# Scatter waits and query rows in a one-core graph network kernel: when POOL waits for a landing, and what it issues in between

## What was changed

`scatter` waits for landings after every fourth tile only where the rows are wide and no function `between` is given. For source rows the waits are gone, and in the projection they are gone too; there POOL sends the query rows that are due before each four of edge scatters, and the last ones after all items. In attention the reloads of the two background slots move from quarters 2 and 6 to quarters 3 and 7.

```diff
-    def scatter(self, pool, j):
+    def scatter(self, pool, j, first, between=None):
         k, uses = self.ring(j)
...
         for t in range(self.TILES_AN_ITEM):
             if t == self.TILES_AN_ITEM // 2 and j + 1 < self.items:
                 self.join(pool, j + 1)
+            if t % 4 == 0 and between is not None:
+                between(2 * (j - first) + t // 4)
             n = self.first_tile(j) + t
             self.nc.gpsimd.indirect_dma_start(out=self.table, out_offset=bass.IndirectOffsetOnAxis(ap=self.place[:, n:n + 1], axis=0),
                                               in_=self.row[:, k, t, :], in_offset=None,
                                               bounds_check=EPAD - 1, oob_is_err=False).then_inc(self.scattered[k], 16)
-            if t % 4 == 3:
+            if t % 4 == 3 and not self.narrow and between is None:
                 pool.wait_ge(self.scattered[k], (uses * self.TILES_AN_ITEM + t + 1) * 16)
...
-    def scatter(self, pool):
+    def scatter(self, pool, between=None):
         for j in range(self.first, self.last):
-            self.rows.scatter(pool, j)
+            self.rows.scatter(pool, j, self.first, between)
+
+    def fours(self):
+
+        return 2 * (self.last - self.first)
...
             @block.gpsimd
             def _(pool):
-                share.scatter(pool)
-                for a in range(TILES):
+                def send(a):
                     pool.wait_ge(bank_free, a * 4 + 1 + 8)
                     q_stored.count(nc.gpsimd.indirect_dma_start(out=q_table, out_offset=bass.IndirectOffsetOnAxis(ap=windows.dense[:, a:a + 1], axis=0),
                                                  in_=out[0][:, a, :], in_offset=None,
                                                  bounds_check=NPAD - 1, oob_is_err=False))
+
+                sent = lambda n: max(n - 1, 0) * TILES // share.fours()
+
+                def between(n):
+
+                    for a in range(sent(n - 1), sent(n)):
+                        send(a)
+
+                share.scatter(pool, between)
+                for a in range(sent(share.fours() - 1), TILES):
+                    send(a)
                 share.finish(pool)
                 q_stored.wait(pool, TILES * 16)
...
-    A_BODY, SCATTERED, LOADED = 2, (0, 2, 4, 6, 8, 10, 12, 14, 16), {2: 0, 6: 1}
+    A_BODY, SCATTERED, LOADED = 2, (0, 2, 4, 6, 8, 10, 12, 14, 16), {3: 0, 7: 1}
```

More of the change, by code:

```diff
@@ L806, in _ @@
                 for j in range(share.first, share.first + ahead):
-                    share.rows.scatter(pool, j)
+                    share.rows.scatter(pool, j, share.first)
                 pool.wait_ge(placed, 1)
```

## The program it belongs to

```python
x = x + _L0_gnn_ref(_layernorm(x), edge_index, ...)
x = x + _L0_ffn_ref(_layernorm(x)[None], ...)[0]
x = x + _L1_gnn_ref(_layernorm(x), edge_index, edge_attr_256, ...)   # edge rows, ordered by dst
x = x + _L1_ffn_ref(_layernorm(x)[None], ...)[0]                     # 32 experts, one per node
x = x + _L2_gnn_ref(_layernorm(x), edge_attr_20, ..., edge_index)    # edge rows, ordered by src
...

def _L1_gnn_ref(x, edge_index, edge_attr, Wq, bq, Wk, bk, Wv, bv, We, Ws, bs):
    q, k, v = (x @ Wq + bq), (x @ Wk + bk), (x @ Wv + bv)      # each as (n, H, C)
    e = (edge_attr @ We).reshape(-1, H, C)
    alpha = jnp.sum(q[dst] * (k[src] + e), axis=-1) / jnp.sqrt(jnp.float32(C))
    ex = jnp.exp(alpha - segment_max(alpha, dst)[dst])
    out = segment_sum((v[src] + e) * (ex / segment_sum(ex, dst)[dst])[:, :, None], dst)
    return out.reshape(n, HC) + x @ Ws + bs
```

## Where the time went without the edit

| | before |
|---|---|
| measured, median of 3 | 5840.55 us |
| the profiled execution | 5835.3 us |
| its span in the trace | 5833.5 us |
| PE / DVE / ACT / POOL busy | 67% / 50% / 29% / 44% |
| mean granted TensorE clock | 0.801 |
| scatters by destination (L1445) | 416, 994 ns each |
| scatters by source (L1445, outside attention) | 208, 998 ns each |
| scatters by source (L1476, in attention) | 208, 1028 ns each |

### Profiler output for the unedited kernel

One profiled execution on the slowest core, in us unless ns is written; L12 is line 12 of the kernel. 1 busy time (PEld: TensorE's weight loads), 2 busy tenths in 40 slices (PEclk: granted clock), 3 DMA queues, 4 the chain that ended last, 5 costly groups with the idle time before them and its releaser, 6 DMA issues. The chain is left out here.

```text
span 5833.5 us, 75138 instructions
## 1 busy us (share of the span) xinstructions
PE 3882.3 (67%) x20734; PEld 3067.6 (53%) x20786; DVE 2902.3 (50%) x5915; ACT 1665.4 (29%) x3757; POOL 2554.6 (44%) x2597
## 2 busy tenths in 40 slices
PE   8765487538888888225057777764999846666358
PEld 6543365536666667114046666653777635555245
DVE  7656372427777777421045555544233444444473
ACT  5443122002222222002024444433333312222123
POOL 0153645456666665554644544432000056666400
PEclk9856688769999999557578888877899967777669
DMA  4153344458999898224145555542000035555500
GB/s 66 38 164 118 118 142 139 156 170 261 271 274 278 271 274 245 81 69 123 32 123 148 161 158 150 148 131 70 15 0 0 4 107 166 167 160 164 150 12 22
DMA packets 642023, 779.41 MB, mean 134 GB/s; under 512 B 149190, under 2 KB 562361, under 8 KB 638106
## 3 DMA queue, kind: packets, MB, share of 16 engines
q0 software_dynamic: 120624, 316.61, 18.4%
q1 hardware_dynamic: 350852, 284.27, 17.3%
q10 hardware_dynamic: 170374, 176.38, 10.0%
HBM read 509.08 MB, written 272.20 MB: 134 GB/s over the span
## 5 line engine op out<-in xcount | busy, mean ns | idle before, releaser
L2583 POOL DMA_INDIRECT fl_far<-x_table,fl_index x416 | 424.5, 1020 | 503.8 <-DVEq L2777 382.0
L2002 POOL DMA_INDIRECT a_far<-kv_table,a_index x416 | 470.2, 1130 | 312.2 <-DVE a_index L2164 197.1
L2620 PE MATMUL ps<-fl_w,fl_hid 128*128 128x256 f32 x1664 | 472.8, 434 | 140.8 <-ACT ps L2692 101.7
L2317 POOL DMA_INDIRECT a_far<-src_table,a_index x416 | 458.4, 1102 | 240.5 <-issue 219.7
L1445 POOL DMA_INDIRECT by_dst<-dst_row,place x416 | 413.5, 994 | 313.4 <-issue 126.5
L2620 PEld LDWEIGHTS ps<-fl_w,fl_hid 128*128 128x128 f32 x1664 | 352.5, 219 | 215.8 <-ACT fl_hid L2688 65.4
L2036 PE MATMUL ps<-a_w,a_edge_t 128*128 128x256 f32 x1664 | 410.7, 391 | 0.0
L2172 DVE TENSOR_TENSOR a_far<-ps,a_far 128x1024 f32<-128x1024 f32 x208 | 254.1, 1221 | 266.0 <-remote 153.2
L2371 PE MATMUL ps<-a_msg,a_same 128*128 128x264 f32 x832 | 287.8, 498 | 94.6 <-ACT a_msg L2400 65.8
L3288 POOL DMA_INDIRECT starts<-p_near,p_at x25 | 24.3, 973 | 709.3 <-DMA starts<-p_zero 694.2
L2036 PEld LDWEIGHTS ps<-a_w,a_edge_t 128*128 128x128 f32 x1664 | 314.0, 199 | 36.6
(11 more groups left out here) (535 smaller groups left out, 9451.4 us busy)
## 6 DMA issues: line engine op xcount, KB each, us to landing
partial<-a_out ACTq DMA_DIRECT2D x208, 546.0 KB
a_edge<-by_dst SPq DMA_DIRECT2D x104, 516.0 KB
partial_f<-fl_out ACTq DMA_DIRECT2D x26, 2056.0 KB
dst_row<-in_edge_attr SPq DMA_DIRECT2D x52, 1024.0 KB
xn_sb<-q_table SPq DMA_DIRECT2D x416, 128.0 KB
fl_keys<-key_rows SPq DMA_DIRECT2D x26, 1024.0 KB
a_keys<-local_rows SPq DMA_DIRECT2D x104, 128.0 KB
xt<-partial SPq DMA_DIRECT2D x14, 512.0 KB
```

The source lines that it names most:

```text
L2002: gathered[b % 4].count(nc.gpsimd.indirect_dma_start(out=far[:, b, u, :], out_offset=None, in_=kv_table, in_offset=bass.IndirectOffsetOnAx ...
L2317: gathered[b].count(nc.gpsimd.indirect_dma_start(out=far[:, b, u, :], out_offset=None, in_=src_table, in_offset=bass.IndirectOffsetOnAxis( ...
L2583: gathered[q * 4 + t // 4].count(nc.gpsimd.indirect_dma_start(out=far[:, q, t, :], out_offset=None, in_=table, in_offset=bass.IndirectOffs ...
L2620: last = nc.tensor.matmul(ps[:, FILT[v], u % 2 * D:(u % 2 + 1) * D], hid[:, qb % 2, k, u * P:(u + 1) * P], w2_sb[:, k, :], start=False, st ...
```

## Forecast, written ahead of the run

POOL's indirect DMAs, one per 1.28 us, were taken to set the pace or sit near what does. Projection 28, source-order items 34 and attention 8 sum to 70 us, so 5770 us from 5840.55; range 5735 to 5815 us.

## Timing with the edit

Change in run time: -0.94%.

The changed kernel takes 5780.06 us (median of 14 runs, 5764.48 to 5825.61), the kernel before, run beside it, 5843.31 us (14 runs, 5799.69 to 5863.56). The ratio of the two means (5786.1 and 5840.8 us) is 0.9906, with a 95% interval of 0.9879 to 0.9933: 0.0094 of 5843 us are 55 us saved, between 39 and 71 us. The medians lie 63 us apart, and the two traces differ by 40.4 us of span.

A forecast was written before the change was run, and what follows sets the result against it.

The forecast's parts named there:

- over 1%: Whole kernel: faster by over 1%, under 5782 us, chance 0.6; within 1% 0.37; slower 0.03.
- The projection, forecast 28 us: Projection: scatters of edges and query rows fill POOL's gaps, last issue near 1189 us instead of 1217.46, 28 us less.
- no other engine works there, so it all lies on the path: Projection, after TensorE's end at 1178.4 us: only POOL works, so all 28 us saved shorten the kernel.
- The forecast's 4 us for five joins: Projection: five joins add 4 us to the 93 us of POOL's 48 edge and 25 query scatters.
- The source-order items, 12.0 us forecast: Source-order items: 12.0 us an item instead of 13.5, so 1.5 us less and not 2.6.
- a ring of two slots whose next load follows a landing: Source-order items: load starts 2.6 us after last issue began, 4.7 us to join, 4.6 for join and four scatters.
- 15 had been forecast for ten items: Expert stage, before the expert rows are fetched: ten source-order items run alone and save 15 us.
- The four items ahead of the sends, 8 us forecast: Expert stage: four source-order items ahead of the sends give 8 us.
- before the routing, where 11 had been forecast: Two norm and merge shares, where POOL ends the stage: about 11 us saved.
- the 34 us forecast: All source-order items: 15 us before the fetch, 8 ahead of the sends, about 11 in norm and merge shares.
- Attention, 8 us forecast: Attention: ScalarE waits 27.6 us in 950 us for the background's landings; 8 us credited.
- The feared other side: Attention: crowded DMA queue makes POOL wait at 26 loads and gathers, costs 90 us, time 5860 us; slower had chance 0.03.

## Review

### Why the prediction was right, and where it missed

**The time and the direction.** Forecast were 5770 us and a range of 5735 to 5815 us; measured 5780.06 us. By the ratio the kernel is 0.9% faster (0.7 to 1.2), so whether it is by over 1%, to which the forecast gave 0.6, the measurement leaves open. The stated cause holds for the kernel before: POOL, issuing one indirect DMA per 1.28 us, set the end of the projection and of the source-order stretches, and there it no longer stands still for landings. The main cause of the measured gain is the source-order scatters without landing waits: an item of eight takes 10.5 us instead of 13.5, and the stretch from the merge to the filter 557.2 instead of 578.8 us. With those waits alone put back it took 583.4 us, and the whole kernel took 0.9956 (0.9937 to 0.9975) of the time of the one before, not 0.9906. The second part is the projection, its last query row 115.0 instead of 127.0 us after its first matmul. That the total came within 10 us of the forecast is in part luck: 70 us were forecast and 55 gained, but only 34 of these 55 lie in the places where the forecast saw 62, and several of its terms were off in opposite directions.

**The projection, forecast 28 us, got 12.** The step that failed is "no other engine works there, so it all lies on the path". That holds for the 39 us behind TensorE's end in the kernel before; it took for granted that TensorE would still need 88 us when POOL's work moved alongside. The matmuls took 116.2 us, because DVE, which frees their banks, took up results late while POOL issued without a pause, and the last query row then waited for DVE. With the landing waits put back in the projection they took 88.2 us again, and POOL 127.5 us. With the waits gone and all query rows behind the scatters they took 141.9 us. So the gain ends where POOL's issues meet engines that go on late beside them. (Those issues alone would have taken some 93 us: 73 at 1.28 us. The forecast's 4 us for five joins were too much. In the projection whose query rows come last, each join adds 0.1 to 0.2 us to the time between two issues.)

**The source-order items, 12.0 us forecast, 10.5 measured.** Here the mechanism, a ring of two slots whose next load follows a landing, was over-priced. The forecast gave 2.6 us from the start of the last issue to the load, and 4.7 us from there to the join, the latter read from a row in which SyncE's other transfers were under way. In the tail after the change SyncE began the load 2.1 us after the start of the last issue (2741.80 to 2743.94 us), and the join followed 3.9 us behind (2747.86 us) without waiting for it. Landing and load together fitted into the five issues between an item's last scatter and that join, so they cost nothing. An item saved 3.0 us where 1.5 was forecast, and from the experts' last DVE operation to the first fetch went from 137.1 to 102.5 us, 34.6 us where 15 had been forecast for ten items.

**The four items ahead of the sends, 8 us forecast, 8.6 lost.** They were done 15 us sooner, but the first send came 68.6 instead of 60.0 us after the first routing matmul. DVE took up the routing result at 46.3 us instead of 21.6, after POOL's unbroken run of scatters. With the waits put back for these four items alone it was 21.6 and 60.0 us. Some 15 us more were lost before the tail: the experts' first transpose came 58.4 instead of 52.6 us after the first send, and from there to the last DVE operation it was 109 us instead of 99. With all source-order waits put back the two were 52.8 and 99.4 us, so the missing waits cost this too; that it is by late starts again is likely and not shown. Terms that were too high and too low cancelled: from first send to fetch 19.0 us were won, and 10.5 us before the routing, where 11 had been forecast. In sum the stretch gained 21.6 of the 34 us forecast.

**Attention, 8 us forecast, none seen from the later reload.** ScalarE's wait went from 27.6 us to nothing, as it should, but it had slack. With the reload moved back to quarters 2 and 6 the wait was 35.2 us and the attention 1130.8 us, within the 1126 to 1140 us of six traces with the later reload (two chips); the kernel's ratio was 0.9917, with intervals that overlap.

**What stays open.** The two stretches account for about 12 + 21.6 = 34 us of the 55 (39 to 71) that the timed runs give. The rest has no shown cause. Attention was 13.8 us shorter in this pair of traces, but six kernels with one and the same attention spread over 14 us, so that says little. (In the pair, 12.0 + 13.8 + 21.6 us less 7 us lost elsewhere make the 40.4 us between the spans.) Why engines go on late beside a stream of scatters is open as well. The feared other side, a crowded queue that costs attention 90 us, did not come: POOL's issues stayed at 0.97 us in the projection and 1130 ns for the gathers.

### What to carry to other kernels

Here a landing wait in a loop of narrow indirect DMAs cost POOL about 1.5 us a time, and where POOL sets the end of the stage and no engine waits for TensorE, as in the tail of the expert stage, taking it out was all gain. Where VectorE or ScalarE must take up TensorE's results at the same time, it has a price, and which way the balance goes must be measured. In the projection the price was 28 us of TensorE's time and the change still gained 12 us. In front of the routing it was more than the gain: no waits in the tail together with waits in front of the routing brought the stretch from merge to filter to 546.6 us against 557.2, and one short stop an item to 539.8 us, against 554.2 for a kernel without such stops on the same chip. These are one trace each, and the single whole times of the two kernels do not tell them from the changed one. Before counting a saved wait of one engine as saved time, look whether the other engines of the stage keep their pace while it runs through.

### What the runs showed of the hardware

**Late take-up.** Unexpected was how late engines that wait for a semaphore go on beside a stream of scatters. The routing result was taken up some 25 us after it was ready (behind a stream of 32 scatters) and 0.12 us after with a landing wait every four. In the projection without waits and with the query rows last, DVE's waits grew along the stream to 4.7, 8.0 and 10.8 us and then were 10.2 and 10.1; eight issues of 1.28 us are 10.2 us, which may be chance. When POOL's stream ended, DVE went on 1.2, 3.8 and 6.1 us after the last issue in three places, and before the last of them the DMA engines had been idle for 3 us. ScalarE was held too: in the norm before the experts its copy out of PSUM waited 3.03 us and went on 1.8 us after POOL's twelfth scatter in a row had ended:

```profile
2471.95 0.99 POOL L1447 DMA_INDIRECT by_src<-src_row,place  x1 [0.30 <-issue]
...
2474.75 6.46 ACT L241 COPY xt<-ps 128x256 f32<-128x256 f32 x20 [3.03 <-PE ps L230]
```

With all source-order waits put back, ScalarE's 25 copies ran without a gap. The operations themselves last as long as ever (0.42 us on DVE), so what is late is the start. Why is not shown by any trace here.

The Trainium skill's page "SBUF — State Buffer", section "Who interferes with whom", gives one rule of contention between engines, the port pair that VectorE shares with GpSimd, and says that a VectorE instruction with at most one SBUF input outside the two-port modes doesn't contend. The held operations here read PSUM and one tile of SBUF, and they last 0.42 us in both kernels, so in their duration the trace agrees. Their late starts, and ScalarE's, are nothing that this rule accounts for.

**Landings.** A landing wait held POOL for 1.65 us beyond its usual 0.30 us after the last narrow scatter of an item. SyncE's queue, which waits for the same landing, started its next load 2.14 us after the start of that scatter's issue, before the change (2773.43 to 2775.57 us) as after it (2741.80 to 2743.94 us). The Trainium skill's page "DMA: Bandwidth & Descriptors", section "Anatomy of one DMA — SWDGE (gpsimd) path", puts the fixed cost of such a DMA at about 2 us, most of it the receipt of the write. The 2.14 us from the start of the issue agree with it.

**TensorE's clock.** TensorE loses time twice, in the gaps and at a lower clock: over the projection's matmuls the granted clock was 0.98 of full speed before and 0.88 after. Two windows, before and after (us, then busy time of PE, PEld, DVE, ACT and POOL with instructions, granted clock, DMA share, GB/s):

```profile
1090.00:1180.00 90.00, 88.00 (x400) 76.97 (x400) 50.95 (x125) 0.00 (x0) 46.02 (x51) 0.98 0.45 150
```

```profile
1093.00:1209.00 116.00, 99.49 (x400) 82.08 (x400) 48.52 (x123) 0.00 (x0) 72.70 (x78) 0.88 0.43 147
```

The same 400 matmuls are 99.5 us of busy time instead of 88.0, and in parts of the stretch the 1.2 GHz level takes the place of the 2.4 GHz level. From 1163 to 1170 us TensorE was busy for 1.7 of 7 us, and in the next 5 us the granted clock was 0.50 and a matmul took 0.44 us; from 1124 to 1133 us, at 1.00, it took 0.21 us. The DMA share is the same, 0.45 and 0.43, which speaks against traffic as the cause of the late starts. With the landing waits put back in the projection the matmuls took 88.2 us in one piece at 0.98, so the lower clock comes with the stops.
